# Layer 1's projections and attention run as one stream, attention steps beside a projection taken in twos, and FFN weight chunks transposed during the last up phases

### What is the reference?

```python
# layer 0
h = a + (gelu(a @ W1 + b1) @ W2 + b2)            # MLP: up, then down
x = layernorm(x + h + x)
x = layernorm(x + fp4(silu(fp4(x) @ fp4(w_gate).T) * (fp4(x) @ fp4(w_up).T)) @ fp4(w_down).T)
# layer 1, attention: 16 heads of 64
qkv = x @ attn_W + attn_b
scores = einsum('bhki,bhqi->bhkq', k, q) / sqrt(64)      # causal
prob = softmax(where(mask, scores, -10000.0), axis=2)
x = layernorm(x + einsum('bhkq,bhkl->bhql', prob, v) @ out_W + out_b)
# layer 1, token-shift FFN
xr = mu_r * x + (1 - mu_r) * x_prev;  xk = mu_k * x + (1 - mu_k) * x_prev
x = layernorm(x + sigmoid(xr @ W_r.T) * (relu(xk @ W_k.T) ** 2 @ W_v.T))
```

### Which lines change?

The attention's steps go block of queries by block of queries, and not head pair by head pair. The 96 chains for q, k and v (v in halves) and the output projections of tiles 0 to 11 become one list, FLOW. Its first 8 chains are run ahead of the FFN's last down, 16 behind it, and the others in halves of four matmuls beside the attention steps of the block before the one that needs them (PLACE). The steps go two by two: scores of both next ones, the half chains, values of both, sums of both; a pair without a chain keeps the old order. Chains are evicted by ScalarE (before, by VectorE). They have the fourth PSUM pair, so the outputs of all units share the third one, and VectorE first copies them out (`free`) and then divides. The bias of v is added there. The last four projections stand between the chains of the mix stage's first block. Weights of layer 1 lie side by side in `square`, and x is transposed block by block through memory during the FFN. Layer norms of layer 1 take the root by GpSimd's `pow` (`rooted`) in place of ScalarE's root. Of the FFN's weight chunks, 4 and 5 are transposed at the third and fourth up phase, 0 to 2 during the fourth, each as soon as the part of W1 in its place has been used, and chunk 3 in two pieces in the last down phase.

```diff
-        STEPS = [(t, qc, kt, max(0, kt * 128 - qc * CW)) for t in range(NH // 2) for qc in range(QC)
...
+        STEPS = [(t, qc, kt, max(0, kt * 128 - qc * CW)) for qc in range(QC) for t in range(NH // 2)
                  for kt in range(4 * (qc + 1))]
...
+        FLOW = q_chains(0) + k_chains(0) + v_chains(0)
+        PLACE = {}
+        for u in range(32):
+            qc, t = divmod(u, 8)
+            if qc < 2:
+                own = (q_chains(qc + 1) + k_chains(qc + 1) + v_chains(qc + 1))[3 * t:3 * t + 3]
+            elif qc == 2 and t < 4:
+                own = k_chains(3)[2 * t:2 * t + 2] + [("o", t, 0), ("o", t, 1)]
+            elif qc == 2:
+                own = (q_chains(3) + v_chains(3))[4 * t - 16:4 * t - 12]
+            else:
+                own = [("o", 4 + t, 0), ("o", 4 + t, 1)]
+            n0, steps = STEPS.index((t, qc, 0, 0)), 4 * (qc + 1)
+            for m in range(2 * len(own)):
+                at = 0 if m < 2 else 1 + (m - 2) * (steps - 1) // (2 * len(own) - 2)
+                PLACE.setdefault(n0 + at, []).append((len(FLOW) + m // 2, m % 2))
+            FLOW += own
...
+        def gate_up(c, up, ft):
+
+            if c < 4:
+                return blk(G4 if ft < 4 else GV, ft % 4, MLP, c * 1024 + up * 512, c * 1024 + up * 512 + 512)
+            at, w = (up * 512, 512) if c == 4 else (1024 + up * 256, 256)
+            return blk(G1, ft, T, at, at + w)
...
+            def flow(i, half):
+
+                kind, a, b = FLOW[i]
+                bank = PSW[3][:, i % 2 * 512:i % 2 * 512 + 512]
+                if half == 0:
+                    if i >= 2 and FLOW[i - 2][0] == "o":
+                        e.wait_ge(dv.at("flow", "sum", *FLOW[i - 2][1:]))
+                    elif i >= 2:
+                        e.wait_ge(ac.at("flow", i - 2))
...
+                for ft in range(4 * half, 4 * half + 4):
+                    if kind == "q":
+                        last = h.matmul(bank, square(0, ft, b * 128, b * 128 + 128), blk(x2t(a), ft, CW),
+                                        start=(ft == 0), stop=(ft == 7))
...
+            for i in range(8):
+                flow(i, 0)
+                flow(i, 1)
             downs(TT - 1)
...
+            for i in range(8, 24):
+                flow(i, 0)
+                flow(i, 1)
...
-                if kt == 0 and u >= 2:
-                    e.wait_ge(dv.at("attn", "out", u - 2))
-                o = PSW[2 + u % 2]
+                e.wait_ge(ac.at("flow", CHAIN["v", kt, t // 4]))
+                if kt == 0:
+                    e.wait_ge(dv.at("attn", "free", u - 1) if u else dv.at("ffn", "sum", TT - 1))
+                o = PSW[2]
...
+            for n in range(0, LAST + 1, 2):
+                beside = PLACE.get(n, []) + PLACE.get(n + 1, [])
+                if n + 2 <= LAST:
                     scores(n + 2)
-                values(n)
-            ends("attn")
-            begin(e, "oproj")
-            e.wait_ge(w_ld.at("oproj"))
-            e.wait_ge(row_l0["outb"].at("all"))
-            for tt in range(TT):
-                pair = PSW[tt % 4]
-                if tt >= 4:
-                    e.wait_ge(ac.at("oproj", "ln", tt - 4))
-                e.wait_ge(x2_ld[tt % 8].at("oproj", tt))
+                if beside:
+                    if n + 3 <= LAST:
+                        scores(n + 3)
+                    for i, half in beside:
+                        flow(i, half)
+                    values(n)
+                    values(n + 1)
+                    sums(n)
+                    sums(n + 1)
+                else:
+                    values(n)
+                    sums(n)
+                    if n + 3 <= LAST:
+                        scores(n + 3)
+                    values(n + 1)
+                    sums(n + 1)
...
+                        if qc == 0:
+                            projection(12 + j)
...
+                for i, half in PLACE.get(n - 2, ()):
+                    if half and FLOW[i][0] != "o":
+                        evicted(i)
...
+                o, q = PSW[2], q_at(qc, t)
+                e.wait_ge(mm.at("attn", "v", unit_end(u)))
+                after()
+                h.tensor_copy(XST[:, 0:512], o[:, 512:1024]).then_inc(*dv.inc())
+                after()
+                h.scalar_tensor_tensor(XST[:, 512:1024], XST[:, 0:512], cols["abv"][:, t:t + 1], o[:, 0:512],
+                                       op0=ALU.mult, op1=ALU.add).then_inc(*dv.inc("attn", "free", u))
+                if tile is not None:
+                    if tile >= 2:
+                        e.wait_ge(x3_st[tile % 2].at(tile - 2))
+                    by_deviation("flow", tile, SUM, rot(tile % 2))
+                after()
+                h.reciprocal(XST[:, 0:512], XST[:, 0:512]).then_inc(*dv.inc())
+                after()
+                h.tensor_tensor(q, XST[:, 512:1024], XST[:, 0:512], op=ALU.mult).then_inc(*dv.inc("attn", "out", u))
...
+            e.wait_ge(mm.at("ffn", "u", 90))
+            square_weight(0, "awq", l0_ld["awq"], "all")
+            e.wait_ge(hq_tr.at("ffn", TT - 1))
+            square_weight(1, "awk", l0_ld["awk"], "all")
+            square_weight(2, "awv", l0_ld["awv"], "all")
+            square_weight(3, "out_W", w_ld, "oproj")
...
+            def rooted(stage, tt):
+
+                b = tt % 8 * 16
+                e.wait_ge(dv.at(stage, "eps", tt))
+                h.tensor_tensor(BST[:, b + 15:b + 16], BST[:, b + 13:b + 14], NHALF[:, :], op=ALU.pow
+                                ).then_inc(*pl.inc(stage, "rs", tt))
...
             def chunk(c, up):
                 w = CHUNKS[c][1]
                 r0 = up * FI + c * 512
-                h.dma_start_transpose(out=gate_up(c, up), in_=dram["wgoA"][r0:r0 + w, :]).then_inc(*ft_ld[c].inc("ffn"))
+                if c < 4:
+                    at = c * 1024 + up * 512
+                    for i, buf in enumerate((G4, GV[:, 0:16384])):
+                        h.dma_start_transpose(out=buf.rearrange("p (f n) -> p f n", n=MLP)[:, :, at:at + 512],
+                                              in_=dram["wgoA"][r0:r0 + 512, i * 512:i * 512 + 512]
+                                              ).then_inc(*ft_ld[c].inc("ffn"))
+                else:
+                    at = up * 512 if c == 4 else 1024 + up * 256
+                    h.dma_start_transpose(out=G1.rearrange("p (f n) -> p f n", n=T)[:, :, at:at + w],
+                                          in_=dram["wgoA"][r0:r0 + w, :]).then_inc(*ft_ld[c].inc("ffn"))
...
+            for k2 in range(8, 32):
+                w2_in(0, k2)
+            for tc in range(1, QC):
+                for k2 in range(8):
                     w2_in(tc, k2)
-
-                    if tc == QC - 1 and k2 >= 8 and k2 % 2:
-                        if k2 == 9:
-                            e.wait_ge(mm.at("mlp", "up", 127))
-                            for k in (42, 43):
-                                e.wait_ge(qw_st[k % 2].at(k))
-                        chunk((k2 - 9) // 4, (k2 - 9) // 2 % 2)
+                if tc == 2:
+                    for k in (40, 41):
+                        e.wait_ge(qw_st[k % 2].at(k))
+                    chunk(4, 0)
+                    chunk(4, 1)
+                elif tc == 3:
+                    for k in (42, 43):
+                        e.wait_ge(qw_st[k % 2].at(k))
+                    chunk(5, 0)
+                    chunk(5, 1)
+                    for c in range(3):
+                        for up in range(2):
+                            e.wait_ge(mm.at("mlp", "up", 99 + 8 * c + 4 * up))
+                            chunk(c, up)
+                for k2 in range(8, 32):
+                    w2_in(tc, k2)
+                    if tc == 3 and k2 in (12, 18):
+                        e.wait_ge(mm.at("mlp", "up", 127))
+                        chunk(3, k2 // 18)
...
+                if tt >= 6:
+                    x2_turned(tt - 6)
...
+            x2_turned(10)
+            x2_turned(11)
```

More of the change, by code:

```diff
@@ L87, in build_core_program @@
         din(v + "_bc", (128, D))
-    for v in ("bq", "bk", "bv", "bfk", "b2", "abv", "outb"):
+    for v in ("bq", "bk", "bv", "bfk", "b2", "outb"):
         din(v + "_row", (1, D))
@@ L202, in mixed, with x3t @@
+        CHAIN = {key: i for i, key in enumerate(FLOW)}
+        FILLED = [CHAIN["v", 4 * qc + 7, 1] for qc in range(QC - 1)] + [len(FLOW) - 1]
+        def x3t(qc):
+            b = (82176, 16384, 20480, 24576)[qc]
+            return BIG[:, b:b + 4096]
         def mixed(qc, i):
-            return blk(G4, i, CW) if qc % 2 else blk(GV, 16 + i, CW)
+            if qc % 2 or i < 8:
+                return strip(3 if i // 8 else qc % 2, i % 8)
+            return BIG[:, 86272 + i % 8 * 512:86784 + i % 8 * 512]
@@ L221, in build_core_program, with x3row @@
[L221 to L227, removed]
+            return BIG[:, 65536 + j * 1024:65536 + j * 1024 + 1024]
+        def x3row(tt):
+            if 4 <= tt < 12:
```

(131 more changed lines are left out.)

314 lines of the change are left out of this document (171 added, 143 removed).

### Where does the old version spend its time?

How to read it: one execution, slowest core, us unless ns; L and a number is a source line. 1 busy time by engine, 2 the same in 40 slices (tenths; PEclk the granted TensorE clock), 3 DMA queues, 4 the chain that set the end, 5 groups by cost and what they waited for, 6 DMA issues and landing times.

```text
span 2242.2 us, 29798 instructions; the slowest of 8 cores (2213.5 to 2242.2 us)
## 1 busy us (share of the span) xinstructions
PE 1992.9 (89%) x10108; PEld 846.3 (38%) x10108; DVE 1341.5 (60%) x2249; ACT 781.7 (35%) x1107; POOL 405.6 (18%) x553
## 2 busy tenths in 40 slices
PE   5997798899999997679999999959999998989997
PEld 1333244344444443234444444424432222233443
DVE  2678666565646465088888888824324444427885
ACT  1573334551515142012122221200018888823222
POOL 5222142223432324000000000110012223220000
PEclk9999899999999998889999999979999999999999
DMA  9994469758482719961112211291010000085011
GB/s 150 152 196 61 99 137 174 132 125 242 114 257 74 233 60 203 212 128 36 38 40 45 45 36 37 47 189 48 1 30 9 1 1 1 1 129 97 38 47 67
DMA packets 283253, 209.34 MB, mean 93 GB/s; under 512 B 224608, under 2 KB 228960, under 8 KB 282592
## 3 DMA queue, kind: packets, MB, share of 16 engines
q0 software_dynamic: 41472, 102.80, 21.8%
q1 hardware_dynamic: 241632, 104.63, 21.8%
HBM read 174.36 MB, written 38.27 MB: 95 GB/s over the span
## 4 chain that ended last, share of the span: by engine, by line
PE 52%; DVE 17%; ACT 9%; issue 7%; SPq 6%; DMA 5%; POOL 3%; DVEq 1%; POOLq 0%; ACTq 0%
PE ps L287 39%; PE ps L407 8%; ACT BIG L686 7%; DVE BST L773 3%; SPq L1292 3%; SPq L1267 2%; DMA XST<-w_gate 2%; PE ps L498 2%; PE ps L291 1%; DMA BIG<-BIG 1%; DVE QSC L968 1%; DVE QG L960 1%; PE ps L481 1%; POOL BIG L1251 1%; DVE ROT L1107 1%
## 5 line engine op out<-in xcount | busy, mean ns | idle before, releaser
L287 PE MATMUL ps<-BIG 128*128 128x512 f16 x5568 | 1243.0, 383 | 132.4 <-DMA BIG<-Wq 28.0
L287 PEld LDWEIGHTS ps<-BIG 128*128 128x128 f16 x5568 | 539.9, 99 | 813.3 <-issue 222.8
L686 ACT ACTIVATE BIG<-ps 128x1024 f16<-128x1024 f32 (+1 forms) x320 | 259.3, 938 | 35.0 <-PE ps L481 34.9
L407 PE MATMUL ps<-BIG 128*128 128x512 f16 x1024 | 235.0, 391 | 39.4 <-DMA BIG<-w2scr 34.7
L1056 DVE RECIPROCAL XST<-ps 128x512 f32<-128x512 f32 x32 | 107.4, 3357 | 168.9 <-PE ps L501 168.2
L287 PE MATMUL ps<-BIG,KVN 128*128 128x512 f16 (+1 forms) x768 | 160.8, 369 | 22.8 <-DVE bct L1018 21.7
L407 PEld LDWEIGHTS ps<-BIG 128*128 128x128 f16 x1024 | 101.2, 100 | 171.5 <-issue 61.8
L649 ACT ACTIVATE BIG<-ps,consts_f_s 128x512 f16<-128x512 f32 x128 | 86.8, 685 | 150.8 <-PE ps L287 150.5
L498 PE MATMUL ps<-BIG 128*64 128x512 f16 (+3 forms) x640 | 120.5, 370 | 19.5 <-POOL BIG L1251 18.4
L773 DVE BATCH_NORM_STATS2 BST<-ps 128x6 f32<-128x512 f32 x128 | 82.9, 690 | 82.0 <-PE ps L291 78.0
L481 PE MATMUL ps<-BIG 64*128 64x512 f16 (+3 forms) x640 | 115.5, 352 | 13.5 <-ACT BIG L686 11.2
(11 more groups left out here) (185 smaller groups left out, 1975.9 us busy)
## 6 DMA issues: line engine op xcount, KB each, us to landing
BIG<-w2scr SPq DMA_DIRECT2D x128, 256.0 KB, 5.2
wgoA<-bct POOLq DMA_DIRECT2D x33, 256.0 KB, 4.7
w2scr<-W POOLq DMA_DIRECT2D x32, 256.0 KB, 7.1
BIG<-W POOLq DMA_DIRECT2D x32, 256.0 KB, 18.7
y<-BIG SPq DMA_DIRECT2D x16, 512.0 KB, 2.7
XST<-w_gate POOLq DMA_DIRECT2D x12, 512.0 KB, 11.1
BIG<-xT POOLq DMA_DIRECT2D x32, 128.0 KB, 22.6
ROT<-w_gate POOLq DMA_DIRECT2D x8, 512.0 KB, 9.7
```

Source lines behind the costliest of these rows:

```text
L287: last = h.matmul(bank, lhs[j], rhs[j][b], start=(j == 0), stop=(j == n - 1 and extra is None))
L407: last = h.matmul(DB[j][half], blk(G3, k2, 512, j * 128, j * 128 + 128), blk(WAB, k2 % 8, 1024, half * 512, half * 512 + 512), start=(k2 = ...
L686: h.activation(prob(n)[:, :, q0:512], PSW[n % 2][:, :].rearrange("p (h c) -> p h c", c=512)[:, :, q0:512], AF.Exp).then_inc(*ac.inc("attn" ...
```

### How long did it take before?

| what | value |
|---|---|
| time, median of 3 | 2251.75 us (2237.57 to 2487.6) |
| profiled execution, its time | 2243.78 us |
| its span, slowest core | 2242.2 us (2213.5 to 2242.2 over the cores) |
| PE busy | 1992.9 us, 89% of the span |
| DVE / ACT / POOL busy | 1341.5 / 781.7 / 405.6 us |
| down phase of the third MLP block | 728 to 793 us, PE busy 63.55 |
| down phase of the last MLP block | 855 to 957 us |
| FFN | to 1459 us |
| first wait of layer 1 | 1459 to 1482 us, PE busy 0.52 |
| qkv, attention | 1482 to 1671 us, 1675 to 1970 us |
| oproj, mix | 1970 to 2057 us, 2057 to 2242 us |

### What was predicted before the run?

TensorE was taken to bound most of the changed stretch, in stages that run dry at their ends. 2242 - 30 (last down phase) - 99 (layer 1) = 2113, plus 10 for lockstep and output bank: 2123 us, between 2080 and 2180.

### What happened to the run time?

New time over old: 0.9659, so faster.

The changed kernel takes 0.966 of the time of the kernel before (ratio 0.9659, 95% interval 0.961 to 0.971): 3.4% faster, some 77 us. The profiled execution took 2162.28 us, beside 2243.78 before. The medians (2199.88 us now, 2247.71 before) hold runs in which one die ran at a lower clock, which the ratio leaves out. The forecast was 2123 us, within 2080 to 2180.

What follows compares the result with a forecast made beforehand.

Steps and rivals of the forecast that it cites:

- the three places where time was to be gained: Last MLP down phase, 30 us off; layer 1's gap, projections and attention, 598 us to 499, 99 us off.
- The transposing loads beside the up phases take 30 us off: Last MLP down phase, 102 us: weight blocks queue behind SyncE's transposes; all chunks but one move beside up phases, 30 us off.
- The feared slowing of the FFN: Part of the strongest opposing case: extra transposes slow the FFN; about 2240 us in all, no gain; within 2%: 0.06.
- The gap of 23 us ahead of layer 1's projections goes: Start of layer 1: the 23 us gap goes, and 24 chains ahead of attention take 44 us.
- In each block of queries the larger engine sets the time: Merged attention and chains: the larger engine paces each block, 68, 92, 136 and 136 us, together 432, plus 5 of seams.
- Attention steps in twos: Attention: the opposing case has the two-step order grow it to 540 us; about 2240 us in all; within 2%: 0.06.
- the wait for the second exponential: Attention, opposing case: in the two-step order scores wait for the second exponential, helping attention grow to 540 us.
- The single output bank: At each unit's end in attention: shares a 10 us addition with the tighter lockstep.
- The last four projections take 18 us and the last stage stays the same: After attention: 18 us for four projections; the last stage, 185 us with VectorE at 136, stays about the same.
- the 10 us added for the tighter lockstep: Attention: 10 us added for tighter lockstep of scores, exponentials and masks and for the single output bank.

### Why was the prediction right, and where it was off?

Right were the direction, the range and the three places where time was to be gained: the last MLP down phase, the gap at the start of layer 1, and projections and attention as one stream. The change made the kernel 3.4% faster (ratio 0.966). The main cause is that TensorE no longer stands still at two seams, places where one stage hands over to the next. The weight blocks of the last MLP down phase no longer queue behind the transposing loads of the FFN's weights: the phase fell from 104 us to 62, and TensorE's wait for these blocks from 34.7 us to 2.9. With the loads put back into it, it took 107 us; the profiled cores were 35 us longer (median), and by the ratios the kernel some 25. And the wait of 22.6 us ahead of the FFN's last down is gone, with one of 2.7 us behind it: the weight loads of layer 1 are held back until the last hidden values are transposed, and eight q chains run meanwhile. With the weight loads let go early again TensorE waited 19 to 22 us there. The two seams are some 45 to 55 us of the 77. The merge of attention and chains with all that goes with it gave the rest.

Step by step:

- *The transposing loads beside the up phases take 30 us off.* Right in mechanism, a little small: the phase lost 42 us, and the fourth up phase gave about 4 of them back. The feared slowing of the FFN didn't come: from the last down phase to the FFN's last up chain it is 505 us before (core 4) and 504 to 506 after.
- *The gap of 23 us ahead of layer 1's projections goes.* It went, but it stood ahead of the FFN's last down, not ahead of the projections, so that down (10 us) is behind it and was missing from the sum: 53.9 us from the last up chain to the first scores, for 44.
- *In each block of queries the larger engine sets the time, so the merged stream takes 432 us, with 5 of seams.* This is the step that failed: it took 467. The four blocks were forecast at 68, 92, 136 and 136 us and took 62.6, 99.8, 145.2 and 159.2. Neither engine ran without waits. In the second and third block TensorE was busy 89 and 132 us, no more than forecast, but waited 10.5 and 13.5 us, mostly for exponentials. In the last block, the largest miss, the forecast let ScalarE set the time with 126 us: ScalarE was busy only 111 and idle 47 waiting for scores, and TensorE was busy 142 us and waited 16. The step was mis-sized for want of TensorE's own work in that block and of the time in which each engine waits for the other. In a full step without a chain TensorE takes 0.88 us and ScalarE 0.93, so there was hardly any idle TensorE for the chains to fill; and at a unit's chain ScalarE starves for up to 3.2 us, as the scores are only two steps ahead. With the exponentials halved the stream took 439 us, of which TensorE was busy 419; with nine tenths of the sums left out it took 448. So TensorE's own work is the greater part of the 467, and the waits for exponentials the next.
- *Attention steps in twos.* The prediction had the wait for the second exponential among its risks. It is real: 32.5 us of waits, 2.7 with the steps one by one. The saving is real too, 20 us of TensorE's busy time. Net it costs 4 us in the stream, too little to be seen in the kernel's time.
- *The single output bank.* It cost little where chains stand beside the units: 3.8 us of waits. With 64 chains run ahead of attention instead, it was 23 us.
- *The last four projections take 18 us and the last stage stays the same.* The projections were about right: their 72 matmuls make some 16 us. The stage grew: from the end of the stream to the last matmul it takes 205 us, for 18 + 171. VectorE got more to do in it: 48 products of one column at 0.22 us, and the statistics of four tiles. Without those products it was 6 to 10 us shorter. What makes up the rest of the 16 us wasn't tried.

That the total came within 2% is partly luck, as misses cancelled. The forecast was 38 us below the 2161 us from the first to the last instruction on the changed kernel's slowest core: the chains ahead of attention, the stream and the stage behind it were set 10, 30 and 16 us too low, and 4 us were lost ahead of the down phase; against that stand the 12 us that the down phase gave beyond the forecast and the 10 us added for the tighter lockstep.

So where did the overlap's gain go? About 193 us of chains and projections left the stages around attention (138.8 ahead of it, 54 for the output projections of 12 of the 16 tiles behind it) and attention grew by 165: only 28 us were hidden. With 64 of the chains run ahead of attention the kernel was 2.0% slower than with them beside it. So chains do hide something: in the first block of queries, whose short units VectorE's copies and divisions pace when no chain stands beside them (and where the clock was lower then), 28 of 42 us, in the second 16 of 42, and in the third 5 of 28. Yet part of these holes comes with the new order: in the kernel before, attention alone took 302 us for all 320 steps, and in the new order the stream is still 402 us with only some 60 us of chains left in it, 40 us more than the two together. So much of what the merge hides is probably a cost that its own order brings. How much of it is the order, the one bank or the lower clock wasn't told apart.

### What carries over to other kernels?

Before work is put beside a stage that "one engine paces", take the period of one step on each engine from the timeline, start to start: here 0.93 us on ScalarE and 0.88 on TensorE, though three pairs of matmuls at 0.22 us each would make 0.66. If both are close, most of the filler is added, and the larger of the two sums is a bound that isn't reached: add the time in which one waits for the other. Look at what a transfer queues behind and what runs beside it: moving ten of twelve transposing loads and holding back one group of weight loads gave more here than merging two stages.

### What did the runs show of the hardware?

- Three small DMA transposes landed 6 us after their issue with no weight loads beside them. With 4 MB of weight loads in flight it was 22 us from their issue to the matmuls that need them, and with 6 MB about 35 us.
- The granted clock was lower where TensorE was fed thinly. In the first 44 us of attention its mean was 0.62 with the chains taken out (TensorE busy 65% of the time) and 0.96 with them (93%). Right ahead of it TensorE had run chains without a pause, at 1.00. The 0.62 is a mix of the two levels: it was at 0.50, the 1.2 GHz level, for most of that time and at 2.4 GHz in between. At the lower level a pair of score matmuls showed 0.61 us for 0.39.
- A VectorE product on one column takes 0.22 us; on 511 columns it takes 0.75.
